# Gram triangle: narrow products before wide ones, three PSUM banks for the wide ones, and a new order in the last set

**Profile.** The page is one execution under the profiler, slowest core; times in us unless marked ns, Lnnn a source line. Parts: engine busy times, 40 slices in busy tenths (PEclk is TensorE's granted clock), DMA queues, the critical chain, the costliest instruction groups (busy, mean ns, idle before and its releaser), DMA issues.

```text
span 238.9 us, 20824 instructions
## 1 busy us (share of the span) xinstructions
PE 219.0 (92%) x9224; PEld 212.3 (89%) x9224; DVE 174.7 (73%) x674; ACT 123.1 (52%) x239; POOL 67.9 (28%) x488
## 2 busy tenths in 40 slices
PE   2883699999999999999999999999999999999970
PEld 2673599999999999999999999999999999999960
DVE  0230278796969697896969696987969696978974
ACT  3540065564819284654729183645648192846540
POOL 1000070331507060422407070513315070704221
PEclk9997589999999999999999999999999999999997
DMA  6999038999999999999999999999999999999124
GB/s 226 400 414 361 11 126 350 413 346 390 394 412 395 398 395 402 396 396 399 361 397 393 413 387 409 377 402 409 361 419 366 396 401 402 384 402 376 74 108 173
DMA packets 21180, 83.83 MB, mean 351 GB/s; under 512 B 2352, under 2 KB 2608, under 8 KB 21168
## 3 DMA queue, kind: packets, MB, share of 16 engines
q1 hardware_dynamic: 21168, 83.70, 90.1%
HBM read 67.17 MB, written 16.52 MB: 350 GB/s over the span
## 4 chain that ended last, share of the span: by engine, by line
PE 87%; DMA 4%; issue 3%; DVE 3%; SPq 1%; ACT 0%; DVEq 0%
PE flip_ps L197 46%; PE wide_ps L209 27%; PE narrow_ps L216 15%; DMA x_rows<-x_dram 4%; DVE triangles L288 2%; SPq L147 1%; DVE corner L298 1%; DVE columns L276 0%; ACT x_flipped L236 0%; DVEq L44 0%; DVE triangles L309 0%
## 5 line engine op out<-in xcount | busy, mean ns | idle before, releaser
L197 PE MATMUL flip_ps<-ident,x_rows 128*128 128x128 f32 x1032 | 119.1, 276 | 5.8 <-DMA x_rows<-x_dram 5.2
L197 PEld LDWEIGHTS flip_ps<-ident,x_rows 128*128 128x128 f32 x1032 | 113.7, 141 | 7.8 <-issue 5.4
L136 POOL COPY triangles<-corner 128x10 f32<-128x10 f32 (+30 forms) x482 | 67.2, 200 | 165.1 <-DVE corner L298 165.1
L236 ACT ACTIVATE x_flipped<-flip_ps 128x512 f32<-128x512 f32 x192 | 101.4, 599 | 14.8 <-PE flip_ps L197 14.7
L288 DVE STREAM_TRANSPOSE triangles<-columns 128x64 f32<-128x64 f32 x496 | 72.4, 209 | 1.7 <-ACT columns L245 1.1
L276 DVE COPY columns<-wide_ps 128x504 f32<-128x504 f32 x64 | 43.7, 683 | 40.7 <-PE wide_ps L209 39.2
L245 ACT ACTIVATE columns<-narrow_ps 128x496 f32<-128x496 f32 x32 | 18.7, 585 | 94.2 <-PE narrow_ps L216 94.2
L209 PE MATMUL wide_ps<-x_flipped 128*32 128x63 f32 x4096 | 65.0, 222 | 2.2 <-issue 1.6
L209 PEld LDWEIGHTS wide_ps<-x_flipped 128*32 128x32 f32 x4096 | 60.0, 112 | 6.4 <-ACT x_flipped L236 2.5
L265 DVE COPY x_flipped<-flip_ps 128x512 f32<-128x512 f32 x64 | 43.9, 686 | 15.9 <-PE flip_ps L197 13.6
L216 PE MATMUL narrow_ps<-x_flipped 128*32 128x31 f32 x4096 | 43.7, 199 | 4.4 <-issue 4.4
(11 more groups left out here) (2 smaller groups left out, 0.2 us busy)
## 6 DMA issues: line engine op xcount, KB each, us to landing
x_rows<-x_dram SPq DMA_DIRECT2D x128, 512.0 KB, 7.1
out_dram<-triangles SPq DMA_DIRECT2D x15, 1008.0 KB, 10.1
out_dram<-triangles SPq DMA_DIRECT2D x1, 444.0 KB, 2.5
out_dram<-triangles SPq DMA_DIRECT2D x1, 316.0 KB, 2.3
out_dram<-triangles SPq DMA_DIRECT2D x1, 248.0 KB, 2.5
x_rows<-x_dram SPq DMA_DIRECT2D x1, 64.0 KB, 4.2
```

What stands on the lines that cost most here:

```text
L136: m = pool.tensor_copy(*packed(parity, c))
L197: t = pe.transpose(flip_ps[:, at:at + P], x_rows[:, l, j, :], ident[:, :])
L236: act.activation(*flips_of(n), ACT.Copy).then_inc(flip_by_act, 1)
```

**Old kernel.**

| | before |
|---|---|
| profiled execution | 240.72 us, its span 238.9 us |
| PE busy | 219.0 us, 92% |
| DVE busy | 174.7 us, 73% |
| ACT busy | 123.1 us, 52% |
| chain that ended last | PE 87%, DMA 4%, issue 3%, DVE 3% |
| one set of the loop in the chain (203.84 to 217.11 us) | 13.27 us, all PE but 0.04 |
| DMA | 350 GB/s over the span; a load lands 7.1 us after issue |
| last matmul of the chain to the end of the span | 229.31 to 238.9 us |

**Task.**

```python
r_dense_features = 0.00021031 + 1.00007 * jax.random.normal(key, (2048, 64, 128), jnp.float32)
_IU, _JU = np.triu_indices(64, k=1)
gram = jnp.einsum('bfd,bgd->bfg', dense_features, dense_features)
return gram[:, _IU, _JU]        # (2048, 2016), fp32
```

**Patch.** In each half PE makes the narrow products first and the wide ones second. The wide products have three PSUM banks (0, 1 for the first half, 2, 0 for the second). Some of PE's waits stand earlier in its stream: those for the first half's data before the last lot of flips, those for the second half's in the middle of the first half's wide products, those for the next set's first lot in the second half's wide products. In the last set ACT moves the second half's wide products, and DVE turns the rows meanwhile. The last stores go out in another order, ACT packs 17 columns of the last corner in place of 14, and the wait for the store of two sets ago stands at the rows and not at the corner.

```diff
@@ -58,7 +58,8 @@
         triangles = [sb(f"triangles{i}", [P, SPAN]) for i in range(2)]
         ident = sb("ident", [P, P])
         flip_ps = ps("flip_ps", [P, RING * BANK])
-        wide_ps = ps("wide_ps", [P, LOT * F])
+        wide_ps = ps("wide_ps", [P, 3 * BANK])
         narrow_ps = ps("narrow_ps", [P, LOT * HALF])
 
         zeroed = sem("zeroed")
@@ -101,9 +102,11 @@
         ACT_BANKS = SET_BANKS // RING * (RING - 1)
         DVE_BANKS = SET_BANKS // RING
         WIDE_BANKS = 2
+        BANK_OF = ((0, 1), (2, 0))
+        PART = LOT // WIDE_BANKS
         SQUARES = HALF // 2
 
-        LONG = HALF + 14
+        LONG = HALF + 17
 
         LAST_PARTS = 3
 
@@ -114,6 +117,12 @@
             rows = x_flipped[:, l // QUADS, l % QUADS].rearrange("d (p j) -> d p j", j=FLIPS)
             lot = flip_ps[:, :].rearrange("d (l j p) -> d l p j", j=FLIPS, p=P)[:, l % 2]
             return rows[:, :, flips], lot[:, :, flips]
+        def wide_of(parity, e, i):
+            at = e * LOT + i * PART
+            products = wide_ps[:, BANK_OF[e][i] * BANK:(BANK_OF[e][i] + 1) * BANK]
+            return (columns[parity][:, NARROW:, at:at + PART],
+                    products.rearrange("r (k c) -> r c k", c=F)[:, :WIDE, :])
 
         def packed(parity, c):
             return (triangles[parity][:, PAD + row_start[c]:PAD + row_start[c + 1]],
@@ -171,63 +180,104 @@
                     store_set(s - 1)
             sp.wait_ge(squares_done, (SETS - 1) * SQUARES + SQUARES // 2)
             store(SETS - 1, 0, row_start[HALF // 2])
-            sp.wait_ge(squares_done, SETS * SQUARES)
-            store(SETS - 1, row_start[HALF // 2], row_start[HALF])
             sp.wait_ge(corner_packed, SETS)
             sp.wait_ge(long_packed, 1)
             store(SETS - 1, row_start[HALF], TRI)
+            sp.wait_ge(squares_done, SETS * SQUARES)
+            store(SETS - 1, row_start[HALF // 2], row_start[HALF])
             for i in range(2):
                 sp.wait_ge(stored[i], 16 * (SETS // 2 + (LAST_PARTS - 1 if i else 0)))
 
         @block.tensor
         def _(pe):
-            def flip(s, lots):
+            def lot_ready(s, l):
+                pe.wait_ge(x_loaded[l], (s + 1) * 16)
+            def bank_free(s, n):
+                if first(s) and n < RING:
+                    return
+                if n % RING == RING - 1:
+                    pe.wait_ge(flip_by_dve, s * DVE_BANKS + n // RING)
+                else:
+                    pe.wait_ge(flip_by_act, s * ACT_BANKS + ((n // RING - 1) * (RING - 1) + n % RING + 1))
+            def flip(s, n):
+                for j in range(n % BANKS * PER_BANK, (n % BANKS + 1) * PER_BANK):
+                    at = (n % RING * PER_BANK + j % PER_BANK) * P
+                    t = pe.transpose(flip_ps[:, at:at + P], x_rows[:, n // BANKS, j, :], ident[:, :])
+                t.then_inc(flip_in_psum, 1)
+            def flip_lots(s, lots):
                 for l in lots:
-                    pe.wait_ge(x_loaded[l], (s + 1) * 16)
-                    for i in range(BANKS):
-                        n = l * BANKS + i
-                        if not (first(s) and n < RING):
-                            if n % RING == RING - 1:
-                                pe.wait_ge(flip_by_dve, s * DVE_BANKS + n // RING)
-                            else:
-                                pe.wait_ge(flip_by_act, s * ACT_BANKS + ((n // RING - 1) * (RING - 1) + n % RING + 1))
-                        for j in range(i * PER_BANK, (i + 1) * PER_BANK):
-                            at = (n % RING * PER_BANK + j % PER_BANK) * P
-                            t = pe.transpose(flip_ps[:, at:at + P], x_rows[:, l, j, :], ident[:, :])
-                        t.then_inc(flip_in_psum, 1)
-            def gram(s, e):
-                at = x_flipped[:, e].rearrange("d q (b f) -> d q b f", f=F)
-                pe.wait_ge(flip_by_act, s * ACT_BANKS + (e + 1) * (ACT_BANKS // HALVES))
-                pe.wait_ge(flip_by_dve, s * DVE_BANKS + (e + 1) * (DVE_BANKS // HALVES))
-                for i in range(WIDE_BANKS):
-                    pe.wait_ge(wide_moved, s * (HALVES * WIDE_BANKS) + (e * WIDE_BANKS + i + 1))
-                    for p in range(i * LOT // WIDE_BANKS, (i + 1) * LOT // WIDE_BANKS):
-                        for q in range(QUADS):
-                            rows = at[:, q, p, :]
-                            m = pe.matmul(wide_ps[q * HALF:(q + 1) * HALF, p * F:p * F + WIDE],
-                                          rows[:, HALF:], rows[:, :WIDE], start=True, stop=True)
-                    m.then_inc(wide_in_psum, 1)
-                pe.wait_ge(narrow_moved, s * HALVES + (e + 1))
+                    lot_ready(s, l)
+                    for n in range(l * BANKS, (l + 1) * BANKS):
+                        bank_free(s, n)
+                        flip(s, n)
+            def rows_of(e):
+                return x_flipped[:, e].rearrange("d q (b f) -> d q b f", f=F)
+            def wide(e, packs):
+                for p in packs:
+                    at = BANK_OF[e][p // PART] * BANK + p % PART * F
+                    for q in range(QUADS):
+                        rows = rows_of(e)[:, q, p, :]
+                        m = pe.matmul(wide_ps[q * HALF:(q + 1) * HALF, at:at + WIDE],
+                                      rows[:, HALF:], rows[:, :WIDE], start=True, stop=True)
+                    if p % PART == PART - 1:
+                        m.then_inc(wide_in_psum, 1)
+            def narrow(e):
                 for p in range(LOT):
                     for q in range(QUADS):
-                        rows = at[:, q, p, :]
+                        rows = rows_of(e)[:, q, p, :]
                         m = pe.matmul(narrow_ps[q * HALF:(q + 1) * HALF, p * HALF:p * HALF + NARROW],
                                       rows[:, :HALF], rows[:, :NARROW], start=True, stop=True)
                 m.then_inc(narrow_in_psum, 1)
 
+            def first_half_ready(s):
+                pe.wait_ge(flip_by_act, s * ACT_BANKS + ACT_BANKS // HALVES)
+                pe.wait_ge(flip_by_dve, s * DVE_BANKS + DVE_BANKS // HALVES)
+                pe.wait_ge(wide_moved, s * (HALVES * WIDE_BANKS) + 1)
+                pe.wait_ge(narrow_moved, s * HALVES + 1)
+            def second_half_ready(s):
+                pe.wait_ge(flip_by_act, (s + 1) * ACT_BANKS)
+                pe.wait_ge(flip_by_dve, (s + 1) * DVE_BANKS)
+                pe.wait_ge(narrow_moved, s * HALVES + 2)
+            def first_bank_free(s):
+                pe.wait_ge(wide_moved, s * (HALVES * WIDE_BANKS) + 2)
+            EARLY = LOT * 3 // 4
             pe.wait_ge(ident_ready, 1)
-            flip(0, range(0, 1))
+            flip_lots(0, range(0, 1))
             with pe.Fori(0, SETS) as s:
-                flip(s, range(1, LOTS))
-                gram(s, 0)
-                gram(s, 1)
-                flip(s + 1, range(0, 1))
+                flip_lots(s, range(1, LOTS - 1))
+                first_half_ready(s)
+                flip_lots(s, range(LOTS - 1, LOTS))
+                narrow(0)
+                wide(0, range(0, EARLY))
+                second_half_ready(s)
+                wide(0, range(EARLY, LOT))
+                narrow(1)
+                wide(1, range(0, PART // 2))
+                first_bank_free(s)
+                wide(1, range(PART // 2, EARLY))
+                lot_ready(s + 1, 0)
+                for n in range(BANKS):
+                    bank_free(s + 1, n)
+                wide(1, range(EARLY, LOT))
+                for n in range(BANKS):
+                    flip(s + 1, n)
 
         @block.scalar
         def _(act):
@@ -250,6 +300,10 @@
                         flip_out(s, n)
                 narrow_out(s, parity, 0)
                 narrow_out(s, parity, 1)
+                if last(s):
+                    for i in range(WIDE_BANKS):
+                        act.wait_ge(wide_in_psum, SETS * (HALVES * WIDE_BANKS) - WIDE_BANKS + (i + 1))
+                        act.activation(*wide_of(parity, 1, i), ACT.Copy).then_inc(wide_moved, 1)
 
             over_sets(act, body)
             act.wait_ge(corner_turned, SETS)
@@ -270,10 +324,7 @@
                     dve.wait_ge(squares_done, (s - 1) * SQUARES)
                 for i in range(WIDE_BANKS):
                     dve.wait_ge(wide_in_psum, s * (HALVES * WIDE_BANKS) + (e * WIDE_BANKS + i + 1))
-                    part = LOT // WIDE_BANKS
-                    at = e * LOT + i * part
-                    products = wide_ps[:, i * BANK:(i + 1) * BANK].rearrange("r (k c) -> r c k", c=F)[:, :WIDE, :]
-                    dve.tensor_copy(columns[parity][:, NARROW:, at:at + part], products).then_inc(wide_moved, 1)
+                    dve.tensor_copy(*wide_of(parity, e, i)).then_inc(wide_moved, 1)
 
             def place(c, of_wide):
 
@@ -288,11 +339,10 @@
                 return dve.transpose(to, rows)
 
             def corner_out(s, parity):
```

(13 more changed lines are left out.)

**Predicted.** PE was taken to bound the loop, filling a 13.27 us set, with the change making it wait for DVE. The sum was 240.3 + 6.0 (loop) - 1.3 (tail) = 245.0 us, range 241.0 to 247.0.

**Effect.** The edit cost 2.0% of the run time.

The changed kernel takes 244.84 us, the median of 4 runs (244.00 to 246.93), beside 240.27 us before (4 runs, 240.25 to 240.76). The ratio is 1.020, with a 95% interval from 1.013 to 1.027: the change made the kernel slower. The profiled execution took 244.00 us, its span 242.2 us.

The account below looks back on a forecast made before the run.

Parts of the forecast that it names:

- The prediction's step on DVE: In the loop: flips come 1.13 us sooner against DVE's work; less 0.53, PE waits 0.6 us a set for DVE.
- the ring bank's slack before: In the loop before: DVE finishes its ring bank at 126.83, bank 7 needs it at about 127.2, 0.37 us of slack.
- little would be caught up within the set: In the loop: DVE's later rounds, 1.74 us each, are no faster than PE's, so little of its delay is caught up.
- The prediction's gain on PE, 0.2 us a set: In the loop: earlier waits and narrow products first hide PE's 0.17 us wait for ACT and a few hundredths elsewhere.
- The sum of the loop: Over the loop: net 0.4 us a set lost, 6 us over 15 sets.
- The tail: At the end: DVE's 2.0 us of rows overlap wide products ending 1.1 us later; with the store's shorter queue, 1.3 us gained.
- the order of the stores: At the end: the store's shorter queue adds to the tail's gain, 0.4 us of the 1.3 us.

**Why the prediction was right, and which of its terms were not.**

**The main cause, shown.** The kernel became slower (244.84 us in place of 240.27) because PE now waits 0.48 us in each set for a copy by DVE. The wide products come last in a set, directly ahead of the next set's flips, so DVE gets the last wide bank 1.1 us later against those flips. DVE works in order: wide copy, corner, six pairs of rows, and only then the ring copy that frees a bank for the eighth bank of flips. Over 15 sets these waits add up to 7.1 us by the idle time of PE's weight loads. Three runs settle it. With DVE's copies of its ring banks four pairs of transposes earlier and PE's stream untouched, the wait was gone, a set took 13.16 us in place of 13.61, and the kernel 238.70 us (ratio to before 0.995, where the change alone has 1.020). With the second half's products back in the old order a set took 13.15 us and the kernel 238.74. With nothing but the new order in the kernel before, the wait appeared (0.54 us) and the kernel took 245.70 us. The Trainium skill's "TensorE: Matmul & The Clock Gate", "Architectural detail: the array is 16× 32×32, not 1× 128×128", calls DVE's and ACT's queues strict FIFO; the trace agrees, the ring copy began at 114.83, 2.67 us after the wide copy, although the 16 flips up to its bank were done by about 113.8 (my estimate, from 28 flips in 3.04 us).

**The prediction's step on DVE.** The prediction took the ring bank's slack before, 0.37 us, and 0.16 us of idle time of DVE from the 1.13 us by which the flips now come sooner, and got a wait of 0.6 us a set. It was 0.48. The size was off mainly by the time from the wide copy to the ring copy: the prediction took 2.83 us (123.15 to 125.98, where the six pairs end), and the changed kernel shows 2.67 us (112.16 to 114.83), since the copy starts before the last transpose has ended when it need not wait for its flips. It was right that little would be caught up within the set: the chain has one wait, and then 36 flips at their usual pace.

**The prediction's gain on PE, 0.2 us a set.** This step failed in its mechanism. The net gain was 0.13 (13.27 plus the wait of 0.48, less 13.62), and it came from elsewhere. The prediction saw 0.17 us of idle time between flips and products, named by the profile as a wait for ACT, and counted on hiding it. It is still there in the changed kernel, with nothing waited for (0.17, released by "issue"), and also with the waits moved alone. It goes with the change from 128x128 flips to 128x32 products: it is in all 12 sets from 60 to 220 us of every trace, whichever products come first. The Trainium skill's "TensorEngine Tiling (Array Packing)", "Key Properties", says that a change of tiling mode drains the TensorE; the traces agree for this change, with 0.17 us each time, while on the way back from products to flips the weight loads are idle only 0.04 to 0.09 us. What shortened is the products. From the first product to the next flips they took 6.14 us before (118.00 to 124.14) and 6.03 in the changed kernel (119.62 to 125.65), and 5.89 with the order alone (119.83 to 125.72). So the order gives 0.25 us a set, and the moved waits with the third bank take about 0.14 back; which of the two does was not tried apart in this order. With the waits moved in the old order, where some stand in narrow products, a set took 13.49 us instead of 13.27. Why narrow products run shorter in the new order was not tried either.

**The sum of the loop.** 13.61 less 13.27 is 0.34 us a set, where 0.4 was forecast: 15 sets give 5.0 us (204.16 in place of 199.12), not 6. It is about the wait of 0.48 less the gain of 0.13.

**The tail.** 1.3 us of gain was forecast: 2.0 us of rows turned while the wide products run, less 1.1 us by which these end later, and, by that sum, 0.4 us for the order of the stores. From the last wide products to the end of the span it was 9.6 us before and with the old last set put back, and 7.5 us in the changed kernel: 2.1 us, less the 1.1 us by which the wide products come later, is 1.0 us. The first two terms held, and the one for the stores is what failed: from DVE's last transpose to the end of the span it is 3.4 us before and after.

**What is left.** 5.0 - 1.0 = 4.0 us, and 4.57 was measured between medians. The profiled execution rose by 3.3 us, because its first set ended 0.8 us sooner: the set's products gave way to the next flips at 30.4 us and not at 31.2. The first pass through the loop has waits of PE on nothing that the profile shows (4.1, 0.8 and 1.5 us in the changed kernel, 3.8, 1.7 and 0.6 before), and the granted clock in it differs from trace to trace. With the old last set put back, which leaves the first sets as in the changed kernel, the first set's products gave way at 31.8 us, 1.4 us later. The changed kernel spread over 2.9 us in 4 runs. The kernel before spread over 0.5 us in 4 runs, but over 2.1 us in the 17 runs taken beside the experiments. That the first pass makes this spread is argued from traces of single executions and not shown. The forecast of 245.0 us came out 0.2 us from 244.84 partly by luck: its terms, each somewhat too large, worked against each other, and the rest is smaller than the spread of the runs.

**What to carry to other kernels.**

Where one engine is full and another has idle time, the one with idle time can still set the pace through the order of its work. Before moving the end of one stage next to the start of the next, follow the consumer's list from the last piece it receives to the first buffer that it must give back, and set that beside the time until the buffer is needed. If the list is too long, move the buffer's copy up: here four pairs of transposes behind the copy and not ahead of it turned +2.0% into -0.5%. And a busy share that stays at nines shows nothing; compare the chain and the weight loads' idle time.

**What the runs showed that I had not expected.**

- A wait for which the profile names no releaser is not free among short products. Waits in a run of 128 narrow products made it 1.31 us long in place of 1.12. Wide runs took 1.89 and 1.90 us in the changed kernel, beside 1.80 and 1.81 with the order alone, but the moved waits are not shown to be the reason: with the waits moved and two banks, a wide run with two of them in it took 1.80 us by its weight loads. The third bank was not tried alone.
- The releaser that the profile names for a short idle time can be a coincidence: 0.17 us "for ACT" before the change is 0.17 us for nothing after it.
- The same 512-column ring copy by DVE took 0.69 us before and 0.65 to 0.66 us in the changed kernel, where it began before the last transpose ahead of it had ended.
